# Non-local attention block on one core: the first and last image's theta and phi placed by engines, another order of the head

## The edit

Images 0 and 15 (`plain`) no longer pass theta and phi through transfers: ACT rounds theta straight into the stack's first rows, in two halves, and copies phi and the second half of theta to the other rows; POOL copies the first half; DVE pools phi in two pieces and writes theta's low part straight into the stack. The scores of these images wait for the engines' semaphores. In the head, PE takes scores(0) ahead of values(1), and theta_phi(2) ahead of the turn of the maxima; DVE, ACT and POOL follow in another order, and the first g_lo moves from POOL to DVE. SP issues the loads of x_t for image 2 and x_n for image 0 without waiting for theta. In the stages SP issues the next x_t loads ahead of theta's transfers, ACT rounds the first half of the next x ahead of theta, and POOL subtracts it ahead of the last two e_low.

```diff
 
+        def phi_loads(i):
+            return 16 * ((i + 1) // 2)
+
         def theta_loads(i):
-            return 6 * 16 * (i + 1)
+            return 6 * 16 * i
 
...
             return theta[THETA + r:THETA + r + 1, i % 3, :].bitcast(f32).rearrange("r (t n) -> r t n", t=TILES)
+
+        def plain(i):
+            return i == 0 or i == LAST
+
+        def plain_before(i):
+            return 0 if i == 0 else 1
 
...
             def theta_into_stack(i):
-                sp.wait_ge(theta_hi_ready, i + 1)
+                sp.wait_ge(theta_hi_ready, i)
                 for h in range(2):
...
                              phi[0:DK, i % 3, :].bitcast(f32)).then_inc(phi_in[i % 2], 16)
-                sp.wait_ge(theta_lo_ready, i + 1)
+                sp.wait_ge(theta_lo_ready, i)
                 for h in range(2):
...
             sp.dma_start(wo_sb[:, :], w_out).then_inc(wo_in, 16)
-            for h in range(2):
-                load_t(1, h)
-            theta_into_stack(0)
-            for h in range(2):
-                load_t(2, h)
+            for i in (1, 2):
+                for h in range(2):
+                    load_t(i, h)
             for h in range(2):
...
             theta_into_stack(1)
+            max_into_stack(0)
             for h in range(2):
                 load_t(3, h)
-            max_into_stack(0)
             for s in range(2, LAST):
                 a, b, d = s, s - 1, s - 2
+                for h in range(2):
+                    if a + 2 < B:
+                        load_t(a + 2, h)
                 theta_into_stack(a)
                 max_into_stack(b)
-                for h in range(2):
-                    if a + 2 < B:
-                        load_t(a + 2, h)
                 store(d, 0)
...
                 store(d, 1)
-            theta_into_stack(LAST)
             max_into_stack(LAST - 1)
...
                 if i == 2:
-                    pe.wait_ge(theta_lo_ready, 1)
+                    pe.wait_ge(plain_lo_ready, 2)
                     pe.wait_ge(phi_pooled, 1)
...
                 elif i > 1:
-                    pe.wait_ge(theta_lo_ready, i + h)
+                    if i == LAST and h == 1:
+                        pe.wait_ge(plain_lo_ready, 4)
+                    else:
+                        pe.wait_ge(theta_lo_ready, i + h - 1)
                     pe.wait_ge(phi_pooled, i + h)
...
             def scores(i, n):
+                if plain(i) and n in (0, 2):
+                    pe.wait_ge(plain_copied[n // 2], plain_before(i) + 1)
+                    pe.wait_ge(plain_lo_ready, 2 * plain_before(i) + n // 2 + 1)
                 if n == 0:
-                    pe.wait_ge(theta_in, theta_loads(i))
-                    pe.wait_ge(phi_in[i % 2], loads(i))
+                    if plain(i):
+                        pe.wait_ge(plain_phi_copied, plain_before(i) + 1)
+                    else:
+                        pe.wait_ge(theta_in, theta_loads(i))
+                        pe.wait_ge(phi_in[i % 2], phi_loads(i))
                     pe.wait_ge(phi_hi_ready, 2 * i + 2)
...
             theta_phi(1)
-            values(1, 0)
             scores(0, 0)
             scores(0, 1)
-            values(1, 1)
+            values(1, 0)
             scores(0, 2)
             scores(0, 3)
+            theta_phi(2)
             turn_max(0)
+            values(1, 1)
             mix(0)
-
             scores(1, 0)
-            theta_phi(2)
             shifted(0, 0)
...
             mix(1)
+            values(2, 0)
             shifted(0, 2)
-            values(2, 0)
             scores(1, 2)
...
                 act.wait_ge(tp_ready, i + 1)
-                if i > 0:
+                if i > 1:
                     act.wait_ge(theta_in, theta_loads(i - 1))
                 nc.scalar.copy(theta_hi[:, :], tp_bank(i)[:, :]).then_inc(theta_hi_ready, 1)
+
+            def plain_theta_high(i):
+                act.wait_ge(tp_ready, i + 1)
+                for h in range(2):
+                    nc.scalar.copy(theta[0:DK, i % 3, HALF * h:HALF * (h + 1)],
+                                   tp_bank(i)[TP * h:TP * h + DK, :]).then_inc(plain_hi_ready, 1)
+
+            def plain_copies(i):
+                act.wait_ge(phi_hi_ready, 2 * i + 2)
+                nc.scalar.copy(phi[DK:2 * DK, i % 3, :], phi[0:DK, i % 3, :].bitcast(f32)).then_inc(plain_phi_copied, 1)
+                act.wait_ge(plain_hi_ready, 2 * plain_before(i) + 2)
+                nc.scalar.copy(theta[2 * DK:THETA, i % 3, HALF:Q],
+                               theta[0:DK, i % 3, HALF:Q].bitcast(f32)).then_inc(plain_copied[1], 1)
 
...
             x_high(0, 1)
+            plain_theta_high(0)
             x_high(1, 0)
-            theta_high(0)
             phi_high(0)
+            plain_copies(0)
             x_high(1, 1)
...
             x_high(2, 0)
+            neg_high(0)
+            g_high(0)
+            theta_high(2)
             x_high(2, 1)
-            g_high(0)
-            neg_high(0)
             G_high(0)
             g_high(1)
-
-            theta_high(2)
             exps(0, 0)
             exps(0, 1)
+            phi_high(2)
             G_high(1)
-            phi_high(2)
             exps(0, 2)
...
                 a, b, d = s, s - 1, s - 2
-                if s > 2:
+                if a < LAST:
+                    x_high(a + 1, 0)
+                if s > 2 and a < LAST:
                     theta_high(a)
...
                     exps(d, 3)
-                if a == 2:
-                    x_high(a + 1, 0)
-                    g_high(a)
-                    x_high(a + 1, 1)
-                elif a < LAST:
-                    x_high(a + 1, 0)
+                elif a == LAST:
+                    plain_theta_high(a)
+                    exps(d, 2)
+                    phi_high(a)
+                    plain_copies(a)
+                    exps(d, 3)
+                if a < LAST:
                     x_high(a + 1, 1)
...
 
+            def theta_copy(i):
+                pool.wait_ge(plain_hi_ready, 2 * plain_before(i) + 1)
+                nc.gpsimd.tensor_copy(theta[2 * DK:THETA, i % 3, 0:HALF],
+                                      theta[0:DK, i % 3, 0:HALF].bitcast(f32)).then_inc(plain_copied[0], 1)
+                pool.wait_ge(plain_copied[0], plain_before(i) + 1)
+
             pool.wait_ge(wo_in, 16)
...
             nc.gpsimd.sem_inc(x_lo_ready, 2)
+            pool.wait_ge(wog_ready, 1)
+            theta_copy(0)
             x_low(1, 0)
...
                                     ALU.subtract).then_inc(wo_lo_ready, 1)
-            g_low(0)
             x_low(2, 0)
...
                 a, b, d = s, s - 1, s - 2
+                if s > 2 and a < LAST:
+                    x_low(a + 1, 0)
+                elif a == LAST:
+                    pool.wait_ge(e_lo_ready, 4 * d + 2)
+                    theta_copy(a)
                 e_low(d, 2)
                 e_low(d, 3)
-                if a == 2:
-                    g_low(a)
+                if s == 2:
                     x_low(a + 1, 0)
-                    x_low(a + 1, 1)
-                elif a < LAST:
-                    x_low(a + 1, 0)
+                if a < LAST:
                     g_low(a)
...
             def phi_pool(i):
-                dve.wait_ge(theta_hi_ready, i + 1)
+                dve.wait_ge(theta_hi_ready, i)
                 if i >= 3:
...
                                 ALU.subtract).then_inc(theta_lo_ready, 1)
+
+            def plain_phi_pool(i):
+                dve.wait_ge(tp_ready, i + 1)
+                if i > 0:
+                    dve.wait_ge(y_ready, TILES * (i - 3) + TILES)
+                for h in range(2):
+                    rows = slice(TP * h + DK, TP * (h + 1))
+                    last = v.tensor_reduce(phi_max[rows, :], tp_bank(i)[rows, :].rearrange("p (w n) -> p n w", w=WIN),
+                                           AX.X, ALU.max)
+                last.then_inc(phi_pooled, 1)
+
+            def plain_theta_low(i):
+                for h in range(2):
+                    pixels = slice(HALF * h, HALF * (h + 1))
+                    dve.wait_ge(plain_hi_ready, 2 * plain_before(i) + h + 1)
+                    v.tensor_tensor(theta[DK:2 * DK, i % 3, pixels], tp_bank(i)[TP * h:TP * h + DK, :],
+                                    theta[0:DK, i % 3, pixels].bitcast(f32), ALU.subtract).then_inc(plain_lo_ready, 1)
+
+            def first_g_low():
+                dve.wait_ge(g_hi_ready, 1)
+                v.tensor_tensor(g_lo[:, :], g_max[:, :], g_hi[:, :].bitcast(f32), ALU.subtract).then_inc(g_lo_ready, 1)
 
...
                                 ALU.subtract).then_inc(x0_lo_ready, 1)
+            plain_phi_pool(0)
+            plain_theta_low(0)
+            phi_low(0)
             g_pool(0, 0)
-            phi_pool(0)
-            theta_low(0)
-            phi_low(0)
-            g_pool(0, 1)
+            maxima(0, 0)
+            maxima(0, 1)
             phi_pool(1)
-            theta_low(1)
```

(34 more changed lines are left out.)

## The computation

```
theta = x W_theta                      # 1024 x 32 per image
phi   = maxpool2x2(x W_phi)            #  256 x 32
g     = maxpool2x2(x W_g)              #  256 x 128
beta  = softmax(theta phi^T)           # 1024 x 256
out   = gamma * (beta g) W_o + x       # 1024 x 256
```

## Baseline

| what | us |
|---|---|
| median of 3 runs | 243.52 |
| the profiled execution, its own time | 244.66 |
| its span in the profile | 242.8 |
| PE busy | 226.0 (93%) |
| DVE, POOL, ACT busy | 183.9, 166.1, 134.8 |
| first output product (L390) starts | 38.22 |
| scores of image 2 start, the first full stage (a = 3) | 45.32 |
| scores of image 14 start, the last projection stage (a = 15) | 209.53 |
| one rounding of half an x (L482, ACT), mean | 1.05 |
| one low part of half an x (L595, POOL), mean | 2.39 |

### One profiled run, no edit

How to read it: one execution, slowest core, us unless ns; L and a number is a source line. 1 busy time by engine, 2 the same in 40 slices (tenths; PEclk the granted TensorE clock), 3 DMA queues, 4 the chain that set the end, 5 groups by cost and what they waited for, 6 DMA issues and landing times.

```text
span 242.8 us, 4344 instructions
## 1 busy us (share of the span) xinstructions
PE 226.0 (93%) x1400; PEld 182.8 (75%) x1400; DVE 183.9 (76%) x459; ACT 134.8 (56%) x258; POOL 166.1 (68%) x119
## 2 busy tenths in 40 slices
PE   7952799999999999999999999999999999989994
PEld 4431459797896969797896969798796969779894
DVE  4535548798787878798787879699787879697775
ACT  3434157574837465584837465584838465544640
POOL 1354639977777959777776959777786959742770
PEclk9998589999999999999999999999999999999999
DMA  6449711886959495886949496886959595747644
GB/s 221 179 137 311 212 32 41 277 315 189 391 124 381 157 335 206 283 306 183 387 136 375 161 311 228 283 306 165 399 153 331 172 337 223 267 153 261 227 202 179
DMA packets 20309, 57.88 MB, mean 238 GB/s; under 512 B 3648, under 2 KB 4928, under 8 KB 20288
## 3 DMA queue, kind: packets, MB, share of 16 engines
q1 hardware_dynamic: 19888, 57.42, 69.1%
q10 hardware_dynamic: 400, 0.20, 0.3%
HBM read 33.88 MB, written 16.78 MB: 209 GB/s over the span
## 4 chain that ended last, share of the span: by engine, by line
PE 80%; DMA 7%; SPq 5%; POOL 2%; ACT 2%; issue 1%; DVE 0%; ACTq 0%
PE out L390 18%; PE proj L238 11%; PE proj L265 10%; PE proj L390 8%; PE shift L350 6%; PE score L295 6%; PE shift L390 6%; PE proj L272 5%; PE score L322 5%; DMA theta<-theta_lo 4%; PE score L390 4%; SPq L157 3%; DMA x_t<-in_xt 3%; POOL e_lo L600 2%; ACT theta_hi L492 1%
## 5 line engine op out<-in xcount | busy, mean ns | idle before, releaser
L600 POOL TENSOR_TENSOR e_lo<-e_sb,e_hi 128x512 fp32r<-128x512 f32 x64 | 81.6, 1288 | 53.3 <-ACT e_sb L527 53.3
L595 POOL TENSOR_TENSOR x_lo<-x_t,x_hi 128x1024 fp32r<-128x1024 f32 x30 | 71.7, 2392 | 2.0 <-ACT x_hi L482 2.0
L524 ACT ACTIVATE e_hi<-shift 128x512 fp32r<-128x512 f32 x60 | 36.2, 603 | 21.0 <-PE shift L350 19.7
L679 DVE TENSOR_REDUCE neg_parts<-score 128x2 f32<-128x512 f32 x64 | 43.7, 686 | 3.9 <-PE score L295 2.8
L390 PE MATMUL out<-G_lo,e_hi 128*128 128x258 f32 x132 | 37.4, 283 | 0.0
L390 PE MATMUL out<-G_hi,e_hi 128*128 128x258 f32 x132 | 37.4, 283 | 0.0
L390 PE MATMUL out<-G_hi,e_lo 128*128 128x258 f32 x132 | 37.2, 282 | 0.0
L527 ACT ACTIVATE e_sb<-shift 128x512 f32<-128x512 f32 x60 | 36.1, 602 | 0.0
L705 DVE SCALAR_TENSOR_TENSOR y_sb<-out,r_sum,x_n 128x256 f32<-128x256 f32 x66 | 31.9, 484 | 4.2 <-DVE r_sum L696 0.5
L482 ACT CAST x_hi<-x_t 128x1024 fp32r<-128x1024 f32 x31 | 31.3, 1052 | 3.6 <-DMA x_t<-in_xt 3.6
L238 PE MATMUL proj<-x_t,w_sb 128*64 128x512 f32 x128 | 32.6, 632 | 0.3 <-DMA x_t<-in_xt 0.3
(11 more groups left out here) (108 smaller groups left out, 477.0 us busy)
## 6 DMA issues: line engine op xcount, KB each, us to landing
x_t<-in_xt SPq DMA_DIRECT2D x32, 512.0 KB, 5.2
x_n<-in_xn SPq DMA_DIRECT2D x32, 512.0 KB, 7.6
out<-y_sb SPq DMA_DIRECT2D x31, 512.0 KB, 6.2
theta<-theta_hi SPq DMA_DIRECT2D x64, 64.0 KB, 3.8
theta<-theta_lo SPq DMA_DIRECT2D x32, 64.0 KB, 2.5
phi<-phi SPq DMA_DIRECT2D x16, 32.0 KB, 3.1
theta<-neg_hi ACTq DMA_DIRECT2D x16, 4.0 KB
theta<-neg_lo SPq DMA_DIRECT2D x16, 4.0 KB
```

Of the source, the lines that this page charges most:

```text
L524: nc.scalar.activation(e_hi[:, i % 2, n, :], shift_bank(i, n)[:, :], ACT.Exp)
L595: nc.gpsimd.tensor_tensor(x_lo[:, i % 2, h], x_t[:, i % 3, h], x_hi[:, i % 2, h].bitcast(f32), ALU.subtract).then_inc(x_lo_ready, 1)
L600: nc.gpsimd.tensor_tensor(e_lo[:, i % 2, n, :], e_sb[:, n, :], e_hi[:, i % 2, n, :].bitcast(f32), ALU.subtract).then_inc(e_lo_ready, 1)
L679: v.tensor_reduce(neg_parts[:, 2 * n:2 * n + 2], score[n % 2][:, :].rearrange("p (t k) -> p t k", t=2), AX.X, ALU.max, negate=True).then_i ...
```

## Forecast, written ahead of the run

Transfers were taken to bound the head and the start of the tail, PE the twelve full stages with one short wait. 243.5 - 6.5 (head) - 3.0 (stages) - 0.3 (tail) = 233.7 us, range 231.3 to 237.8.

## Measured

Faster: a run takes 2.6% less time than it did.

The changed kernel took 237.07 us (median of 4 runs, 235.84 to 237.92) beside 243.56 us before (median of 4): the ratio is 0.9739, 95% interval 0.9678 to 0.9800. The profiled execution took 236.68 us, its span is 234.7 us. Ratios are taken from fast runs of the two kernels alone and are not exactly the quotients of the medians.

A forecast was written before the change was run, and what follows sets the result against it.

The forecast's parts named there:

- Image 0's scores start near 13 us, image 1's theta is rounded near 14.6, its last transfer lands near 21: Head: without image 0's transfers, scores(0) start 4 us earlier, theta's rounding moves from 17.1, its last landing from 28.3.
- The first output product near 31.5 us: Head: values(1), mix and shifts wait on DVE's longer line; first output product near 31.5 us instead of 38.4.
- 6.5 us off in the head: Head: dropping image 0's transfers brings the first output product earlier, counted as 6.5 us in the sum.
- From there on as before: Head to first full stage: the sum kept the head's 6.5 us whole, with no term for a loss there.
- 3.0 us from twelve stages: Full stages: half of x_lo moved ahead on POOL, g_lo over 1 us earlier, a 0.25 us mix wait gone each.
- 0.3 us from the tail: Tail: image 15's scores wait 1.98 us of transfer, but DVE works in four pieces; 0.3 us gained.
- The other side: x loads ahead of theta's transfers make the scores wait: Full stages: theta's transfers stretch past 6.32 us, scores wait 1 us in each of twelve, about 246 us; slower: chance 0.03.

The follow-up runs named there:

- the first trace: Profiled execution of the changed kernel in the first comparison with the kernel before: 236.68 us, span 234.7 us.
- the second: Trace of the unedited changed kernel, run again in a later comparison beside the kernel with both head losses taken away: 237.14 us, ratio 0.9708.

## Review

### Why the prediction held its range and missed its point

The time fell by 2.6% (0.9739, 0.9678 to 0.9800). The main cause is that image 0 no longer goes through transfers: with these put back, the x loads of image 2 behind them and all else as changed, the kernel took 242.47 us instead of 237.1. The second cause is POOL's order in the full stages, which makes g's low part ahead of the time at which the mix needs it: with that order put back alone it took 240.48 us. The forecast was 233.7 us, 3.4 too fast, inside its range of 231.3 to 237.8 but near the upper end.

- **Image 0's scores start near 13 us, image 1's theta is rounded near 14.6, its last transfer lands near 21.** They did so at 13.50, 14.72 and 21.14 us. The transfer took 1.99 us with no load of x beside it, against 6.32 before beside one. The Trainium skill, "DMA: Bandwidth & Descriptors", section "Anatomy of one DMA — SWDGE (gpsimd) path", gives about 2.0 us of fixed cost for a DMA that GpSimd issues. The 1.99 us of the transfer here, from SP's queue, come close to it.
- **The first output product near 31.5 us.** This step failed: it came at 33.00 in the first trace and at 31.76 in the second. Measured from the first projection of theta and phi, which started at 7.51 us before the change, the forecast means 24.0 us; it was 25.12 and 24.60. The forecast has no term for the clock. The trace shows a granted clock of 0.50 (1.2 GHz) from 24.9 to 31.0 us, after gaps of PE of 1.68 and 0.63 us while DVE worked off its line. With PE kept busy in these gaps by unread matmuls the clock stayed at 1.00 (2.4 GHz) and the stretch was 22.9 us, so the half clock cost 2.2 us beside the first trace and 1.6 beside the second. At full clock the product would thus have come about 1 us earlier than forecast: the rest of the forecast's stretch was that much too long and hid a part of the missing term, which is luck. The half clock was to be seen before: the page had the same dip, three slices from 18 to 36 us. The Trainium skill, "TensorE: Matmul & The Clock Gate", section "HAM oscillation — how this bites in real kernels", describes PE waiting for data, being throttled, and doing the next work slowly; the trace agrees, with mix(1) at 1.62 us instead of 0.72.
- **6.5 us off in the head.** The forecast's own times, 38.4 and 31.5, are 6.9 us apart, and from 38.22, where the product starts in the timeline before, it is 6.7; the sum took 6.5. The stretch up to the product became 5.6 us shorter in the first trace and 6.1 in the second.
- **From there on as before.** The sum took the whole gain of the head through to the stages. This failed too: in stage 2 POOL now subtracts half of image 3's x (2.35 us) ahead of g's low part, mix(2) waits, and the first full stage came 8.26 instead of 7.10 us after the first output product. With g's low part first the 1.16 us were gone. The new order was right for the full stages, where that half fits ahead of the exponentials' low parts, but stage 2 kept it behind these and ahead of g's.
- **3.0 us from twelve stages.** The mechanism held: the wait of about 0.26 us at the mix went away, and it came back with POOL's order. The size moves between traces: 3.42 us in the first trace of the changed kernel, 1.71 in the second, and 3.9 in the two kernels with PE kept busy in the head, in which no stage waited for the maxima's transfer. The early rounding of x on ACT ahead of theta's, counted as nothing, held theta up by nothing in the stage that was read.
- **0.3 us from the tail.** It was 0.55 in the first trace and 0.30 in the second, not tried by itself.
- **The other side: x loads ahead of theta's transfers make the scores wait.** Theta's low part took longer, 3.6 us in the median instead of 2.5, but no trace of the changed kernel shows PE waiting for theta in a full stage.
- **Not foreseen: the maxima's transfer.** By taking 0.3 us out of each stage, the change shortened the time from its issue to the shifts from 3.13 us (109.37 to 112.50) to 2.81 (104.00 to 106.81). In one trace of the changed kernel PE waited for it in one stage, in the other in four, and the twelve stages were 1.7 us longer in the second. In the one trace before the change, and in the one with POOL's order put back, where the time is 3.14 us again (106.64 to 109.78), no stage waits for it. Why the same small transfer takes 3.0 to 3.6 us in some stages was not tried.

With the two losses of the head taken away together, g's low part first in stage 2 and PE kept busy in the gaps, the kernel took 233.78 us, beside 237.14 for the changed kernel in the same comparison. That this is nearly the forecast of 233.7 does not make each term right. By the traces 2.9 us of the difference lie ahead of the first full stage; the twelve stages are 2.2 us shorter as well, since none of them waits for the maxima, and whether the fuller head has a part in that was not tried. The two profiled executions of the kernel before and the changed one differ by 8.0 us and the medians by 6.5, because the profiled one of before was 1.1 us above its median, and the one of after 0.4 below.

### What to carry to other kernels

A chain of small transfers at the start of a pipeline costs its time at every link: here 1.99 us for the last transfer of a link, 6.32 beside a large load, and about 0.6 for each issue ahead of it. In the head, where PE has little else to do, the engines' copies of 0.40 to 0.62 us each were cheaper though they use more instructions. When a head is shortened, sum PE's part of it at the clock that the trace grants after its gaps, and follow the gain up to the first repeated stage: an order that is right for the full stages can hold the one before them. A wait removed from every stage can move the bound to what has the next smallest room, here a transfer with 0.3 us less of it.

### What the runs showed of the hardware that was not expected

- The length of the half-clock stretch changes from run to run of one program: the mean granted clock from 24.9 to 31.0 us was 0.50 in one trace of the changed kernel and 0.72 in another. With PE's gaps filled it was 1.00 in both kernels tried.
- 25 matmuls of 256 columns that nobody reads fitted into PE's gaps, and the kernel with them was not slower than without: 236.02 us beside 237.1.
- A transfer of 4 KB took 3.02 to 3.58 us from issue to landing in some stages, while a theta transfer of 64 KB in the head, with no load of x beside it, took 1.99.
